# Four decoder layers on eight cores: the last three blocks of each expert stage go down tile by tile, with the first tile's statistics between, and the first tile's router products stand between the turns

## The chip, the cores and the metric

One Trainium2 chip, all 8 of its cores, each running the same program on its own data with no exchange between them. The metric is the device time in microseconds of the slowest core. A core has five engines with queues of their own: PE (TensorE, matmuls; its weight loads are the rows PEld), DVE (VectorE), ACT (ScalarE), POOL (GpSimd) and SP (SyncE, which here issues the DMAs). They meet only at semaphores.

## The reference, cut to what matters

Sixteen sequences of 128 tokens, 256 wide, float32 (`x` is 16 x 128 x 256; the context `ctx` is 16 x 128 x 64), go through four layers, each an attention and a feed-forward stage with a residual around each (below is one layer; four differ in heads, experts and weights):

```python
x = x + attention(layernorm(x), ctx)      # 16 or 32 heads, one of them with its own K/V and a causal mask
x = x + ffn(layernorm(x))
# ffn 0: softmax router, top 2 of 8 experts of 176, and a shared expert of 352
# ffn 1: sigmoid router, groups, top 8 of 32 experts of 128, and a shared expert of 256
# ffn 2: ternary weights (gate, up and down), an RMS norm of the hidden 1024
# ffn 3: sigmoid router, top 2 of 8 experts of 176, and a shared expert
# every expert: down(silu(gate(x)) * up(x)), weighted by the router
```

## The kernel before, in words

Each core holds two tiles (`NT = 2`) of 128 tokens in `X`, and works through the stages A0 (attention), wc (its output product), F0 (experts), A1, F1, wq (query product), A2, wout, F2, A3, F3. The order of the work on each engine is written out by hand: one function per engine runs through the stages in this order, and an engine takes its instructions strictly in that order, waiting at semaphores. Matmul operands are split in a high and a low float32r part, so a product is two or three matmuls; a plain float32 matmul shows as two records.

**Experts** (`experts`, PE from L1355, DVE from L1058). A stage is a loop over blocks of 128 hidden units: 14 in F0 and F3 (the `weighed` stages), 34 in F1, 8 in F2. `gate_up` (L1358) makes gate and up of a block for both tiles, ACT takes the SiLU (L747), DVE multiplies (`mul`, L1064) and, in F0 and F3, weighs the hidden units by the router (`weigh`, L1071). `down` (L1403) multiplies the block with its down weights some steps later: one matmul per tile, tile 0 then tile 1, and raises `dn`. In F0, F2 and F3 the downs of all blocks add up in PSUM, in bank 6 for tile 0 and bank 7 for tile 1; in F1 each block has its bank (4 or 5) and DVE adds it to `X` with the token's weight (`add`, L1091). In F0 and F3 the downs of blocks 11, 12 and 13 follow behind the last `gate_up`; in F2 the squares (L1436, for the RMS norm) and downs of blocks 5, 6 and 7 do.

At a stage's end DVE waits for the last down (L1138), in F2 also for the squares, from which it makes `R1` (L1142) and POOL a root `RI` (L609). It adds bank 6 to `X` for tile 0 (L1151, F2: L1148), takes its statistics (`stats`, L816: L819, L821, L823), then the same for tile 1. Each `VE` goes to POOL, which takes the root (`root`, L460), and DVE normalises with it (L827).

**Attention** (DVE from L1006, PE from L1253). The order of its steps is a list, `ORDER`. DVE first makes the queries of units 0 and 1 (`queries`, L964; both belong to tile 0), three instructions each: L827, L971, L978; PE turns them (step T, L1263) and multiplies them by the keys (step F, L1276), DVE takes maxima (L1019), and after the four F steps of unit 0 it makes the queries of unit 2, of tile 1. ACT copies their high parts (L658) in its own order. While PE waits for the first queries it runs 18 matmuls of 512 columns whose result nobody reads (`keep_clock`, L1191, called with `IDLE_ATT` at L1483 and L1495). In A1 POOL has this list: the roots of both tiles (L595), two causal masks (L449 to L456), two memsets of `VU_A`, a memset of `KS` of 4096 elements a partition (L479).

**Turns** (`turn`, PE L1203, DVE L843). Before F1 and F3 (`FIRST_TILE_EARLY`) tile 0 is normalised inside the attention (L1026) and turned while the last unit is still at DVE: PE transposes it (L1215), runs 2 filler matmuls, then for tile 1 another 6 (`IDLE_TURN`), waits for the normalised tile 1, and transposes it. ACT copies the high part (`high`, L646), DVE takes the low part (L853). `router` (L1220) multiplies both tiles with the router's weights, six matmuls each (L1229, L1232), into bank 5, at the head of the first `gate_up`; ACT's exponential (L718) reads them.

```python
                    if name not in ("wc", "wout") and t == (name in FIRST_TILE_EARLY):
                        keep_clock(IDLE_TURN[name], B[1], IDENTR[:], KS1["A0" if name == "F0" else "A1"][:, 0])
...
                    if name in FFN and (t == 0 or name == "F2"):
                        keep_clock(2, B[1], IDENTR[:], KS1["A0" if name == "F0" else "A1"][:, 0])
```

## Time and profile before

| | us |
|---|---|
| three runs | 343.61, 342.18, 343.05; median 343.05 |
| the profiled execution's own time | 341.98 |
| its span, slowest core (core 1) | 340.2 |
| spans of cores 0 to 7 | 336.5, 340.2, 336.3, 339.8, 339.3, 336.1, 338.3, 335.7 |
| their mean granted TensorE clock | 0.975, 0.965, 0.975, 0.965, 0.965, 0.985, 0.969, 0.978 |
| busy on core 1 | PE 307.8, PEld 252.5, DVE 201.4, ACT 160.5, POOL 150.2 |

The span runs from the first to the last instruction of a core; 1.8 us of the execution's time lie around it. A row of the timeline gives the start, the busy time, engine, line and operation, what it writes and reads, its count, and in brackets how long the engine was idle before it and what ended that. Starts are us from the span's start. A matmul's row starts a little behind the load of its weights, so PE's order is best read from the PEld rows.

### The profile page before, as it was taken

To read this page: it belongs to the slowest core of one execution; us is meant where nothing else is said; L and a number is where in the kernel's file an instruction comes from. 1 tells how busy PE (TensorE), PEld (TensorE's weight loads), DVE (VectorE), ACT (ScalarE), POOL (GpSimd) and SP (SyncE) were. 2 spreads that over 40 slices of the span, in tenths; PEclk is the share of its full clock that TensorE was granted. 3 is DMA by queue.
4 is the path that set the end of the run, shared out by engine and by line. 5 is a ranking of instruction groups with operands and counts; after the bars stand their busy time and mean duration, and the time that the engine had idled before them with its cause. 6 is when DMAs were issued, how large, how long until landed. Compare 5 with 4: busy or idle time off the path is not lost.

```text
span 340.2 us, 6264 instructions; the slowest of 8 cores (335.7 to 340.2 us)
## 1 busy us (share of the span) xinstructions
PE 307.8 (90%) x2139; PEld 252.5 (74%) x2139; DVE 201.4 (59%) x516; ACT 160.5 (47%) x335; POOL 150.2 (44%) x225
## 2 busy tenths in 40 slices
PE   7877999899689799999899999789799989889996
PEld 5635999795344499899788897567699745489995
DVE  5648656888674455467676677556544595353332
ACT  3693353721965434546554332375346177633310
POOL 4189734668252005599887864122000313003420
PEclk9997999999795979999999999999799999999999
DMA  6576133871141003456655564000000012002200
GB/s 157 152 199 174 66 92 71 237 188 33 31 123 33 1 2 112 136 168 186 173 171 157 165 204 144 2 0 2 0 2 1 3 46 79 0 2 72 84 3 31
DMA packets 21039, 29.77 MB, mean 88 GB/s; under 512 B 2832, under 2 KB 11408, under 8 KB 20880
## 3 DMA queue, kind: packets, MB, share of 16 engines
q1 hardware_dynamic: 21008, 29.37, 30.6%
q8 instruction: 18, 0.29, 0.4%
q14 instruction: 13, 0.11, 0.1%
HBM read 29.10 MB, written 0.26 MB: 86 GB/s over the span
## 4 chain that ended last, share of the span: by engine, by line
PE 62%; DVE 13%; POOL 9%; ACT 8%; issue 6%; DMA 1%; SPq 0%; DVEq 0%; ACTq 0%; POOLq 0%
PE B L1384 12%; PE B L1429 6%; PE B L1386 6%; POOL WL L508 5%; PE B L1427 5%; PE B L1194 4%; PE B L1300 4%; PE B L1285 3%; PE B L1263 3%; PE B L1276 3%; DVE QX L1019 2%; PE B L1381 2%; PE B L1331 2%; POOL QD L535 2%; DVE WL L1051 2%
## 5 line engine op out<-in xcount | busy, mean ns | idle before, releaser
L508 POOL TENSOR_TENSOR WL<-WS,WH 128x256 fp32r<-128x256 f32 x120 | 89.4, 770 | 85.0 <-ACT WH L626 85.0
L1384 PE MATMUL B<-XT,WH 128*128 128x256 f32 x496 | 110.3, 303 | 0.0
L1384 PEld LDWEIGHTS B<-XT,WH 128*128 128x128 f32 x496 | 83.0, 193 | 1.9 <-issue 0.4
L747 ACT ACTIVATE SIL<-B 128x256 f32<-128x256 f32 x70 | 26.8, 384 | 82.8 <-PE B L1384 79.8
L1386 PE MATMUL B<-XT,WL 128*128 128x256 f32 x248 | 65.3, 284 | 0.0
L1064 DVE TENSOR_TENSOR AV<-B,SIL 128x256 f32<-128x256 f32 x70 | 29.4, 421 | 43.0 <-PE B L1384 36.9
L1386 PEld LDWEIGHTS B<-XT,WL 128*128 128x128 f32 x248 | 48.1, 194 | 1.1
L1019 DVE TENSOR_REDUCE QX<-B 128x4 fp32r<-128x512 f32 x48 | 31.5, 688 | 20.9 <-PE B L1276 20.5
L1427 PE MATMUL B<-WD,AV 128*128 128x256 f32 x136 | 35.4, 383 | 3.8 <-DVE X L1091 3.7
L626 ACT CAST WH<-WS 128x512 fp32r<-128x512 f32 x62 | 37.9, 618 | 0.0
L693 ACT ACTIVATE EX<-B 128x512 f32<-128x512 f32 x48 | 29.1, 606 | 15.0 <-PE B L1285 10.4
L1194 PE MATMUL B<-KS_A,IDENTR 128*128 128x512 f32 (+1 forms) x123 | 33.6, 404 | 0.0
L460 POOL TENSOR_TENSOR RS<-VE,HALF 128x1 f32<-128x1 f32 x16 | 9.5, 591 | 47.8 <-DVE VE L823 47.8
L1427 PEld LDWEIGHTS B<-WD,AV 128*128 128x128 f32 x136 | 23.1, 189 | 7.5 <-issue 3.1
L1091 DVE SCALAR_TENSOR_TENSOR X<-B,WGT,X 128x256 f32<-128x256 f32 x64 | 27.7, 473 | 0.5 <-PE B L1427 0.3
L1429 PE MATMUL B<-WD,AV 128*128 128x256 f32 x112 | 27.4, 379 | 0.0
L1194 PEld LDWEIGHTS B<-KS_A,IDENTR 128*128 128x128 f32 x123 | 22.8, 202 | 3.5
L1285 PE MATMUL B<-QXT,KS_A 128*128 128x512 f32 x40 | 21.4, 534 | 4.4 <-ACT QXT L689 4.4
L1263 PE MATMUL B<-IDENT,QX 128*128 128x128 f32 x128 | 20.6, 287 | 3.9 <-DVE QX L978 1.6
L1300 PE MATMUL B<-EX,VU_A 128*32 128x128 f32 x384 | 22.0, 305 | 1.6 <-ACT EX L693 1.6
L1263 PEld LDWEIGHTS B<-IDENT,QX 128*128 128x128 f32 x128 | 15.4, 145 | 8.2 <-DVE QX L1019 2.9
L1429 PEld LDWEIGHTS B<-WD,AV 128*128 128x128 f32 x112 | 19.8, 190 | 1.9
(188 smaller groups left out, 472.3 us busy)
## 6 DMA issues: line engine op xcount, KB each, us to landing
WS<-wb SPq DMA_DIRECT2D x62, 256.0 KB, 3.0
WD<-wb SPq DMA_DIRECT2D x62, 128.0 KB, 2.8
QA<-qw SPq DMA_DIRECT2D x12, 256.0 KB, 3.9
LWRAW<-lw SPq DMA_DIRECT2D x1, 1072.0 KB, 9.5
X<-x SPq DMA_DIRECT2D x2, 128.0 KB, 3.1
out<-X SPq DMA_DIRECT2D x2, 128.0 KB, 1.8
BC<-bias_c SPq DMA_DIRECT2D x1, 128.0 KB, 10.2
CTX<-ctx SPq DMA_DIRECT2D x1, 64.0 KB, 2.2
```

Of the source, the lines that this page charges most:

```text
L508: last = nc.gpsimd.tensor_tensor(WL[:, idx % RING, cols], WS[:, idx % RAW, cols], WH[:, idx % RING, cols].bitcast(F32), ALU.subtract)
L626: nc.scalar.copy(WH[:, idx % RING], WS[:, idx % RAW]).then_inc(S.whi, 1)
L1019: nc.vector.tensor_reduce(maxima, of_step, AX, ALU.max).then_inc(S.mx, 1)
L1064: nc.vector.tensor_tensor(AV[:, n % HELD], B[2 + n % 2][:, 0:T], SIL[:, n % 3], ALU.mult).then_inc(S.mul, 1)
L1194: nc.tensor.matmul(bank[:, 0:of.shape[1]], by, of, start=True, stop=True)
L1263: last = nc.tensor.transpose(bank[:, tokens(j)], QX[:, n, tokens(j)].bitcast(F32), IDENT[:])
L1285: last = nc.tensor.matmul(B[2 + s % 2][:], KS1[a.keys][:, n, tokens(s)], QXT2[:, n % 2], start=True, stop=True)
L1300: last = nc.tensor.matmul(B[6 + n % 2][bass.ts(j, STRIP), tokens(s)], values_of, EX[:, (q0 + s) % 4, tokens(j)], start=True, stop=True, sk ...
L1384: last = nc.tensor.matmul(bank[:, 0:T], WH[:, k, at], x, start=first, stop=final)
L1386: nc.tensor.matmul(bank[:, 0:T], WL[:, k, at], x, start=False, stop=False)
L1427: last = nc.tensor.matmul(B[4 + n % 2][:, bass.ts(t, D)], hidden, WD[:, idx % RING], start=True, stop=True)
L1429: last = nc.tensor.matmul(B[6 + t][:, 0:D], hidden, WD[:, idx % RING], start=i == 0, stop=i == f.n - 1)
```

## The change

DVE's ends of F0, F2 and F3 are cut in two, `finish(f, 0)` and `finish(f, 1)`. The first waits for a new semaphore `half`, which PE raises when tile 0's last down is made; PE takes the last three blocks for tile 0, then for tile 1 (`last_downs`). Tile 1's end, with its statistics, goes into the next attention, behind the queries of units 0 and 1. In F1 the last two blocks are added tile by tile, with the tile's statistics behind. Before F1 and F3 the router's six products of tile 0 take the place of the 2 fillers behind tile 0's transposes, and write bank 3; the first up product into bank 3 waits for the exponential.

```diff
+        def router_bank(name):
+            return B[3 if name in FIRST_TILE_EARLY else 5]
+        def down_bank(i):
+            return B[4 + i % 2]
...
-                    of_all = B[5][:, 0:NT * n].rearrange("p (t n) -> p t n", t=NT)
+                    of_all = router_bank("F1" if f is F1 else "F3")[:, 0:NT * n].rearrange("p (t n) -> p t n", t=NT)
...
-            def attention(a, to_stats=None):
+            def attention(a, to_stats=None, before=None):
                 dve.wait_ge(S.qpad, a.index + 1)
                 for n in range(2):
                     queries(a, n)
+                if before is not None:
+                    finish(before, 1, a.stats)
...
                 if f is F1:
-                    for i in range(f.n - LAG - 1, f.n):
-                        add(i)
-                    dve.wait_ge(S.y, f.n)
+                    add(f.n - LAG - 1)
+                    dve.wait_ge(S.y, f.n - LAG)
                     for t in range(NT):
+                        for i in range(f.n - LAG, f.n):
+                            dve.wait_ge(S.dn, f.step + i + 1)
+                            last = nc.vector.scalar_tensor_tensor(out=X[:, t], in0=down_bank(i)[:, bass.ts(t, D)],
+                                                                  scalar=WGT[:, t, i - 2:i - 1], in1=X[:, t], op0=ALU.mult, op1=ALU.add)
+                            if i < f.n - 1:
+                                link(last)
+                        last.then_inc(S.xhalf, 1)
+                        dve.wait_ge(S.xhalf, t + 1)
                         stats(to_stats, t)
                     return
-                dve.wait_ge(S.dn, f.step + f.n)
                 if f is F2:
                     dve.wait_ge(S.ss, f.n)
...
+                finish(f, 0, to_stats)
+
+            def finish(f, t, to_stats):
+                at = NT * (F0, F2, F3).index(f) + t
+                if t:
+                    dve.wait_ge(S.dn, f.step + f.n)
+                else:
+                    dve.wait_ge(S.half, at // NT + 1)
+                if f is F2:
+                    dve.wait_ge(S.rms, t + 1)
+                    done = nc.vector.scalar_tensor_tensor(out=X[:, t], in0=B[6 + t][:, 0:D], scalar=RI[:, t:t + 1],
+                                                          in1=X[:, t], op0=ALU.mult, op1=ALU.add)
+                else:
+                    done = nc.vector.tensor_tensor(X[:, t], B[6 + t][:, 0:D], X[:, t], ALU.add)
+                done.then_inc(S.acc, 1)
+                if to_stats:
+                    dve.wait_ge(S.acc, at + 1)
+                    stats(to_stats, t)
...
-            attention(ATT["A1"], 3)
+            attention(ATT["A1"], 3, F0)
...
-            attention(ATT["A3"], 7)
+            attention(ATT["A3"], 7, F2)
             turn("F3")
             experts(F3)
+            finish(F3, 1, None)
...
                     last.then_inc(S.ln_t, 1)
-                    if name in FFN and (t == 0 or name == "F2"):
+                    if t == 0 and name in FIRST_TILE_EARLY:
+                        router(name, 0)
+                    elif name in FFN and (t == 0 or name == "F2"):
                         keep_clock(2, B[1], IDENTR[:], KS1["A0" if name == "F0" else "A1"][:, 0])
...
                     if i == 0 and f is not F2:
-                        router(name)
+                        router(name, *range(name in FIRST_TILE_EARLY, NT))
...
                             ge(pe, S.mul, n - 1)
+                            if i == 1 and name in FIRST_TILE_EARLY:
+                                pe.wait_ge(S.ep, f.route + 1)
...
+                def last_downs():
+
+                    for t in range(NT):
+                        for i in range(f.n - 1 - LAG, f.n):
+                            n = f.step + i
+                            if f is F2:
+                                if t == 0:
+                                    squares(i)
+                                    pe.wait_ge(S.al, i + 1)
+                                w, res = WQ[:, bass.ds(N_GU + i * D, D)], B[6 + t][:, 0:D]
+                                nc.tensor.matmul(res, AH[:, n % 3, tokens(t)], w, start=False, stop=False)
+                                last = nc.tensor.matmul(res, AL[:, n % 3, tokens(t)], w, start=False, stop=i == f.n - 1)
+                            else:
+                                idx = f.w + i
+                                if t == 0:
+                                    pe.wait_ge(S.sw, routed_at(f, i) + 1)
+                                    pe.wait_ge(DSEM[idx % RING], 16 * (idx // RING + 1))
+                                last = nc.tensor.matmul(B[6 + t][:, 0:D], AV[:, n % HELD, tokens(t)], WD[:, idx % RING],
+                                                        start=False, stop=i == f.n - 1)
+                            if t:
+                                last.then_inc(S.dn, 1)
+                        if t == 0:
+                            last.then_inc(S.half, 1)
...
-                    if f is not F2:
+                    if weighed(f) and i >= f.n - 1 or f is F2 and i >= f.n:
+                        if i == (f.n - 1 if weighed(f) else f.n):
+                            last_downs()
+                    elif f is not F2:
                         for b in downs_of_step(f, i):
                             down(b)
```

## Rows read from the trace of the kernel before

**Rows 1.** The page's first line.

```profile
span 340.2 us, 6264 instructions; the slowest of 8 cores (335.7 to 340.2 us)
```

**Rows 2.** The chain of waits, core 1: start, us, what.

```profile
74.89 4.20 PE B L1194 x18
```

**Rows 3.** Timeline of core 1, the end of F0 and the first queries of A1.

```profile
72.02 2.47 PEld L1429 LDWEIGHTS B<-WD,AV 128*128 128x128 f32 x12
72.79 0.42 DVE L1071 TENSOR_TENSOR AV<-B,AV 128x256 f32<-128x256 f32 x1
74.51 4.14 PEld L1194 LDWEIGHTS B<-KS_A,IDENTR 128*128 128x128 f32 x18
74.92 0.42 DVE L1151 TENSOR_TENSOR X<-B,X 128x256 f32<-128x256 f32 x1 [1.11 <-PE B L1429]
76.06 0.15 DVE L823 TENSOR_SCALAR VE<-MV 128x1 f32<-128x1 f32 x1
76.30 0.55 POOL L460 TENSOR_TENSOR RS<-VE,HALF 128x1 f32<-128x1 f32 x1 [1.32 <-DVE VE L823]
77.35 0.35 DVE L827 TENSOR_SCALAR XN<-X,MV,RS 128x128 f32<-128x128 f32 x1
78.70 0.59 PEld L1263 LDWEIGHTS B<-IDENT,QX 128*128 128x128 f32 x4
```

**Rows 4.** Timeline, A1: `VE`, memset, unit 2's query; the last two rows are core 0's.

```profile
77.26 0.15 DVE L823 TENSOR_SCALAR VE<-MV 128x1 f32<-128x1 f32 x1
81.63 3.52 POOL L479 MEMSET KS<- 128x4096 f32 x1
83.30 1.93 DVE L827 TENSOR_SCALAR XN<-X,MV,RS 128x128 f32<-128x128 f32 x1
85.26 0.30 ACT L658 CAST QX<-XN 128x128 fp32r<-128x128 f32 x1 [3.26 <-DVE XN L827]
77.58 0.15 DVE L823 TENSOR_SCALAR VE<-MV 128x1 f32<-128x1 f32 x1
81.95 3.51 POOL L479 MEMSET KS<- 128x4096 f32 x1
```

**Rows 5.** Timeline of core 1, the turn before F1.

```profile
115.51 1.70 PEld L1194 LDWEIGHTS B<-KS_A,IDENTR 128*128 128x128 f32 x8
115.82 0.37 ACT L646 CAST XT<-B 128x256 fp32r<-128x256 f32 x1 [1.03 <-PE B L1215]
117.30 0.41 DVE L853 TENSOR_TENSOR XT<-B,XT 128x256 fp32r<-128x256 f32 x1
118.05 0.41 DVE L827 TENSOR_SCALAR XN<-X,MV,RS 128x256 f32<-128x256 f32 x1 [0.34 <-POOL RS L460]
118.52 0.20 PEld L1215 LDWEIGHTS B<-IDENT,XN 128*128 128x128 f32 x2 [1.30 <-DVE XN L827]
118.69 0.19 PEld L1229 LDWEIGHTS B<-LW,XT 128*128 128x128 f32 x1
118.80 0.19 PEld L1232 LDWEIGHTS B<-LW,XT 128*128 128x128 f32 x1
```

**Rows 6.** Timeline of core 1, the end of F1.

```profile
209.35 0.73 PEld L1427 LDWEIGHTS B<-WD,AV 128*128 128x128 f32 x4 [0.25 <-issue]
209.54 1.85 DVE L1091 SCALAR_TENSOR_TENSOR X<-B,WGT,X 128x256 f32<-128x256 f32 x4 [0.31 <-PE B L1427]
```

**Rows 7.** Timeline of core 1, the end of F2 and the first queries of A3.

```profile
264.02 0.43 DVE L1077 TENSOR_TENSOR AL<-AV,AH 128x256 fp32r<-128x256 f32 x1 [0.50 <-ACT AH L755]
265.32 4.05 PEld L1194 LDWEIGHTS B<-KS_A,IDENTR 128*128 128x128 f32 x18
265.64 0.22 DVE L1142 TENSOR_SCALAR R<-B 128x1 f32<-128x1 f32 x2 [1.19 <-PE B L1411]
269.00 0.35 DVE L827 TENSOR_SCALAR XN<-X,MV,RS 128x128 f32<-128x128 f32 x1
270.15 0.42 PEld L1263 LDWEIGHTS B<-IDENT,QX 128*128 128x128 f32 x4 [0.79 <-issue]
270.48 0.29 DVE L978 TENSOR_TENSOR QX<-XN,QX 128x128 fp32r<-128x128 f32 x1
```

**Rows 8.** Timeline of core 1, the turn before F3 and the end of F3.

```profile
300.35 0.41 DVE L827 TENSOR_SCALAR XN<-X,MV,RS 128x256 f32<-128x256 f32 x1 [0.33 <-POOL RS L460]
300.81 0.20 PEld L1215 LDWEIGHTS B<-IDENT,XN 128*128 128x128 f32 x2 [1.29 <-DVE XN L827]
337.03 0.76 DVE L1151 TENSOR_TENSOR X<-B,X 128x256 f32<-128x256 f32 x2 [1.71 <-PE B L1429]
```

**Rows 9.** Windows, early F1, core 1, then core 0; behind the parentheses PEclk.

```profile
120.00:124.00 4.00, 4.00 (x23) 4.00 (x23) 1.69 (x7) 1.89 (x3) 0.00 (x0) 0.57 0.00 0
120.00:124.00 4.00, 4.00 (x33) 3.89 (x32) 3.37 (x23) 0.85 (x3) 0.00 (x0) 1.00 0.00 0
```

More of the change, by code:

```diff
@@ L218 @@
     "axn qh qhi qlo tq q1 f mx rq q2 st ex pv ot tb rd on o qpad "
-    "w0 w1 w2 w3 d0 d1 d2 d3 d4 d5 d6 d7 whi wlo wlo_dve gate gu sil mul wb ah al dn y ones sq ss ms rms acc "
+    "w0 w1 w2 w3 d0 d1 d2 d3 d4 d5 d6 d7 whi wlo wlo_dve gate gu sil mul wb ah al dn y ones sq ss ms rms acc half xhalf "
     "ld_q0 ld_q1 group q_a q_g q_sum q_s q_d q_m q_r q_k q_out"
@@ L1143, in experts @@
                                                 ALU.mult, ALU.add).then_inc(S.ms, 1)
-                for t in range(NT):
-                    at = NT * (F0, F2, F3).index(f) + t
-                    if f is F2:
-                        dve.wait_ge(S.rms, t + 1)
-                        done = nc.vector.scalar_tensor_tensor(out=X[:, t], in0=B[6 + t][:, 0:D], scalar=RI[:, t:t + 1],
-                                                              in1=X[:, t], op0=ALU.mult, op1=ALU.add)
-                    else:
-                        done = nc.vector.tensor_tensor(X[:, t], B[6 + t][:, 0:D], X[:, t], ALU.add)
-                    done.then_inc(S.acc, 1)
-                    if to_stats:
-                        dve.wait_ge(S.acc, at + 1)
-                        stats(to_stats, t)
+                finish(f, 0, to_stats)
[15 more added lines that the diff above has]
+                    stats(to_stats, t)
             nc.vector.memset(XT[:, 0].bitcast(F32), 1.0)
@@ L1216, in turn, with router @@
                     last.then_inc(S.ln_t, 1)
-                    if name in FFN and (t == 0 or name == "F2"):
+                    if t == 0 and name in FIRST_TILE_EARLY:
+                        router(name, 0)
+                    elif name in FFN and (t == 0 or name == "F2"):
                         keep_clock(2, B[1], IDENTR[:], KS1["A0" if name == "F0" else "A1"][:, 0])
-            def router(name):
+            def router(name, *tiles):
                 n, at = LIN_N[ROUTER[name]], LIN_AT[ROUTER[name]]
-                for t in range(NT):
-                    res = B[5][:, bass.ts(t, n)]
+                for t in tiles:
+                    res = router_bank(name)[:, bass.ts(t, n)]
                     for part in range(2):
@@ L1232, in router @@
                                 nc.tensor.matmul(res, x, LW[:, 1, w], start=False, stop=False, skip_group_check=True)
-                last.then_inc(S.ln_mm, 1)
+                if t == NT - 1:
+                    last.then_inc(S.ln_mm, 1)
             def product(name):
@@ L1421, in down @@
                         ge(pe, S.y, i - 1)
-                        if i == 1:
-                            pe.wait_ge(S.ep, f.route + 1)
                     for t in range(NT):
```

## The prediction

> **What bounds the kernel now.** I read the page first: a span of 340.2 us on the slowest core [rows 1]. The execution took 341.98 us, the median run 343.05; my sum is made on 341.98 and carried to the median, 1.07 us higher. Then the chain of waits: it runs through PE nearly all the way, and what matters here is that it also runs through PE's filler, 18 matmuls whose result nobody reads, ahead of A1 [rows 2]. Then the timeline of the five places that the change touches. In all of them the question is the same: does the stage behind wait for DVE's ends and statistics, which the change speeds up, or for something that it leaves or lengthens?
>
> **End of F0, queries of A1 [rows 3, 4].** PE loads weights for the last six downs from 72.02 to 74.49 without a gap (12 records, 0.206 us each), the filler from 74.51 to 78.65, and the first queries at 78.70: no idle time. DVE's queries of unit 0 began at 77.35 and were ready in time; PE's filler sets this hand-over, with DVE 0.3 to 0.4 us in front.
>
> New order. Tile 0 needs blocks 11 and 12, four loads, until 72.02 + 0.83 = 72.85, then block 13, which DVE has weighed at 72.79 + 0.42 = 73.21; PE sees it at 73.27. The old order came to block 13 only at 73.67. So PE stalls 0.42 us, ends its downs at 74.91 and turns the first queries at 79.12: **0.42 us later**. What DVE gains: its end of tile 0 began 0.43 us behind PE's last load (74.49 to 74.92); now tile 0's last load ends at 73.68, so the end starts at 74.11, `VE` comes 1.14 later at 75.25, the root takes the 0.24 + 0.55 us that it took from 76.06, and the normalised query starts at 76.08 instead of 77.35. These 1.27 us are hidden behind the filler: worth nothing.
>
> What comes behind costs more. The end of tile 1 now stands behind two queries. Both take 1.77 us in the undisturbed case (269.00 to 270.77 [rows 7]), so it starts at 77.85, and tile 1's `VE` at 78.99 instead of 77.26, 1.73 later. POOL's list starts from this one: root, masks, memsets, and 4.37 us after `VE` the memset of `KS`, 3.52 us long [rows 4]. DVE's query of unit 2 starts at 83.30 and takes 1.93 us instead of the 0.35 that the same instruction takes at 77.35: it ends at 85.23, 0.08 us behind the memset's end at 85.15. So a memset in progress holds this DVE instruction back. ACT, in order, waits 3.26 us for it (85.26), and PE's scores wait for ACT. New: the memset runs from 78.99 + 4.37 = 83.36 to 86.88, DVE asks at 83.30 + 0.42 = 83.72, inside it, and ends at 86.96 instead of 85.23: **+1.73 us** (it holds the 0.42). If the memset had not begun yet, the 1.58 us of stall would fall away: 83.72 + 0.35 = 84.07, which is 1.16 before 85.23. The ends of this term are -1.16 and +1.73; I take the upper, as the race has 0.36 us to spare.
>
> The Trainium skill, SBUF — State Buffer, section "Who interferes with whom", says that DVE's two-port modes and GpSimd lock a shared pair of ports and that the one that issues first keeps it for its whole instruction. By this rule the loser changes with the order, and the lower end is what the rule gives when DVE is first; the trace shows only the case with the memset first.
>
> **Turns before F1 and F3 [rows 5, 8].** Before: 8 filler loads from 115.51 to 117.21 (0.213 each), 1.30 us idle, transposes of tile 1 at 118.52 as soon as DVE has it (118.05 + 0.41). The six router products of tile 0 start at 118.69, 0.11 apart, and fill the time in which ACT and DVE split tile 1: they were hidden, so moving them gains nothing. New: they stand ahead of the 6 fillers, and the last two wait for DVE's low part of tile 0 (117.30 + 0.41 = 117.71). PE resumes at 117.77, ends them at 117.99, the fillers at 117.99 + 6 x 0.213 = 119.27, and turns tile 1 there instead of at 118.52: **+0.77 us**, in F1 and again in F3, whose rows repeat the pattern (normalised tile at 300.76, transposes 0.05 later). The wait for the exponential stands a whole block later than the products; it has over 2 us of cover and costs nothing. Bank 3 was free by then.
>
> **End of F1 [rows 6].** DVE's last four adds run from 209.54 to 211.39, 0.46 each; PE's last down is loaded at 210.08, so the fourth is not earlier than about 210.5. The new order puts block 32's add of tile 1 behind that point instead of before it, one add more on the way to the two statistics that both turns wait for: +0.47, and two links of 0.05 to 0.08 more: **+0.55**. Tile 0's earlier statistics gain nothing, as DVE normalises tile 0 only after tile 1's.
>
> **End of F2, queries of A3 [rows 7].** Here DVE is late: the filler ends at 265.32 + 4.05 = 269.37, the queries are turned at 270.15, 0.78 later. The squares now end before the last downs, so `R1` starts just behind DVE's last low part (264.45), at some 264.7 instead of 265.64, and with the wait for tile 1's statistics gone the queries start at 267.5 instead of 269.00. PE waits 0.1 us more for that low part, so its filler ends at 269.5, and the turn comes there: **-0.6 us** of the 1.5 that DVE gains; the filler is late next. POOL has only short memsets here.
>
> **End of F3 [rows 8].** The same stall of 0.42 for block 13 (the pattern of F0), against one add of 0.38 less behind the last down (0.76 for two at 337.03). **0.0**; the output's first half leaves early, the second sets the end.
>
> **Sum.** 1.73 + 0.77 + 0.55 - 0.6 + 0.77 = +3.2 us: 345.2 for the profiled execution, 346.3 on the median. A1, F1, A2 and F3 go on as chains that start from the shifted instruction (weights are loaded well ahead), so I carry the shifts whole; absorbed by other waits at best by half, which gives 344.7.
>
> **Clock.** PE's granted clock falls to its lower level (1.2 GHz) after thin stretches. In early F1 core 1 has 0.57 where core 0 has 1.00, with 23 weight loads against 32 in the same 4 us [rows 9]; that is 4 x 0.43 = 1.7 us. The new turns hold PE idle for about 0.7 us (until ACT's copy of tile 0 at 115.82 + 0.37), 1.1 and, for tile 1's copy, 0.7 us where it was idle once for 1.3 [rows 5], and A1's wait grows. A dip more on the slowest core costs 1.7 us, one less gives 1.7 back. I take none and keep both in the range.
>
> The Trainium skill, TensorE: Matmul & The Clock Gate, section Part 1, says that throttled is the default and activity releases it. By that rule the thinner turns would cost one such dip more, and the sum would be 4.9.
>
> **Rivals.** (a) *DVE wins the race for the memset.* It needs POOL 0.36 us later or DVE earlier by that. Then A1's term is -1.16 and the sum +0.3: 343.4. For it: POOL's spacing might stretch where it meets DVE. Against: core 0 has the same 4.37 (77.58 to 81.95 [rows 4]). Chance 0.12. (b) *One more dip of the clock*: 348.0. For it: thinner PE work; against: the dips come on some cores only, and the slowest core had one in F1 already. 0.2. (c) *The filler does not hold*: PE starts the queries when DVE has them. Then A1's turn comes at 77.1 (76.08 and the 0.93 + 0.05 us that unit 0 needs), 1.6 earlier, DVE asks for unit 2 at 81.7, ahead of the memset, and ends at 82.05, 3.2 earlier; A3 gives its 1.5; with +2.1 from the turns and F1: -2.6, 340.5, **faster**. It decides from the point where the first queries of A1 start before about 78.3. Against it: PE's loads follow each other without a gap [rows 3], and PE takes its queue in order. Unless the filler ran shorter, this cannot be; 0.07. (d) *Shifts are absorbed*, half of the sum: 344.7. 0.1. (e) The change does what it says in PE's order without doubt; that it does nothing to time (343) has 0.03. The forecast keeps 0.48.
>
> **How the numbers follow.** A measurement of this kernel tells about 0.5%, 1.7 us, from no change: below 341.3 is faster, above 344.8 slower. Slower: the forecast, (b) and a little of (d): 0.72. Same: (a), most of (d), (e): 0.19. Faster: (c) and a dip less together with (a): 0.09. The range runs from 343.6, above (a) and (c), to 348.6, above (b), and leaves out some 0.2; the forecast's own is 345.2 to 347.4.
>
> **What would show it.** Right: PE's stall of some 0.4 us ahead of block 13's first down in F0 and F3; the first queries of A1 without idle time behind the filler; DVE's L827 of unit 2 over 3 us long beside the memset; tile 1's transposes directly behind the 6 fillers in both turns; in A3 the queries directly behind the filler and 0.6 us nearer to F2's end. Wrong: that L827 at 0.35 us in A1 (then (a)); queries in A1 ahead of 78.3 (then (c)); a total over 348 with granted clocks below 0.965 (then (b)).

## The result and the profile after

The changed kernel takes 353.14 us (median of four runs, 353.06 to 353.43) against 342.62 (four runs, 340.40 to 343.61) for the kernel before: ratio 1.0299, 95% interval 1.0255 to 1.0343. It is slower, as forecast, but by 10.5 us where 3.2 were forecast, and 4.5 us above the upper end of the range. The profiled execution took 353.43 us. Times in this document are medians of all executions, while ratios and their intervals leave out those in which the cores of a die ran longer at a lower clock, so a ratio can differ by up to 0.2% from the quotient of two medians.

The page's first line, to be read against [rows 1], and then the list of cores:

```profile
span 351.5 us, 6260 instructions; the slowest of 8 cores (345.3 to 351.5 us)
```

```profile
core 0: 345.3 us, clock 0.960
core 1: 347.9 us, clock 0.956
core 2: 351.5 us, clock 0.932
```

Before, these three had 336.5 at 0.975, 340.2 at 0.965 and 336.3 at 0.975. So every core is longer, and every core's mean granted clock is lower. To see where, I cut the span at the starts of DVE's `VE` instructions (one for each layer norm and tile, the instruction of the second row in the fence on F1's end below). The starts taken are those of tile 1's `VE` ahead of F0, tile 0's in A1, tile 1's ahead of F1, behind F1 and ahead of F2, tile 0's in A3 and tile 1's ahead of F3; each row is the difference of two of them, and the last that of the span's end and the last start. "Clean" is a core whose stage shows no low clock beyond what all cores share.

| Stage | before, clean | before, slowest core (1) | after, core 0 | after, slowest core (2) |
|---|---|---|---|---|
| F0, to tile 0's `VE` | 41.4 | 41.42 | 41.14 | 40.52 |
| A1, to the turn before F1 | 38.6 | 41.17 | 41.56 | 44.19 |
| F1, to its end | 94.09 | 95.62 | 97.40 | 99.59 |
| A2 with its turn | 33.0 | 33.39 | 33.66 | 33.68 |
| F2, to tile 0's `VE` | 20.29 | 21.42 | 20.10 | 20.03 |
| A3 | 31.87 | 31.87 | 32.39 | 32.43 |
| F3, to the span's end | 40.65 | 40.67 | 44.33 | 45.76 |

Two things stand out. A1, F1 and F3 each lose some 3 to 4 us, and F3, forecast at +0.8, loses 3.7 on seven cores (against a clean core) and 5.1 on core 2. Cores 2, 4 and 6, with 44.2 to 44.3 in A1, have a low clock there that cores 1 and 3 had before too (41.15 against 38.6). Between the two slowest cores the rows differ by 10.6 us in sum: A1 +3.0, F1 +4.0, F3 +5.1, F0 -0.9, F2 -1.4, the rest +0.9; 0.7 more lies ahead of the first row.

**End of F0 and A1.** The timeline of core 0, PE's weight loads:

```profile
72.73 0.74 PEld L1480 LDWEIGHTS B<-WD,AV 128*128 128x128 f32 x4
73.98 1.59 PEld L1480 LDWEIGHTS B<-WD,AV 128*128 128x128 f32 x8 [0.51 <-DVE AV L1079]
75.60 4.15 PEld L1215 LDWEIGHTS B<-KS_A,IDENTR 128*128 128x128 f32 x18
79.80 0.59 PEld L1287 LDWEIGHTS B<-IDENT,QX 128*128 128x128 f32 x4
```

Four loads, a stall of 0.51 us (0.42 forecast) for block 13's weighed product, the other eight, the filler, and the queries directly behind it, as in [rows 3]. Then POOL and DVE of core 0, against [rows 4]:

```profile
83.89 3.51 POOL L485 MEMSET KS<- 128x4096 f32 x1
```

```profile
79.58 0.15 DVE L829 TENSOR_SCALAR VE<-MV 128x1 f32<-128x1 f32 x1
84.39 3.09 DVE L833 TENSOR_SCALAR XN<-X,MV,RS 128x128 f32<-128x128 f32 x1
87.59 0.29 DVE L984 TENSOR_TENSOR QX<-XN,QX 128x128 fp32r<-128x128 f32 x1
```

The memset starts 4.31 us behind tile 1's `VE` (4.37 before), DVE asks 0.50 us after it started, and is held until 0.08 us behind the memset's end. So an instruction that takes 0.35 us alone takes 3.09.

**The turns.** PE's loads in the turn before F1, core 0, against [rows 5]:

```profile
115.49 0.25 PEld L1236 LDWEIGHTS B<-IDENT,XN 128*128 128x128 f32 x2
116.44 0.19 PEld L1252 LDWEIGHTS B<-LW,XT 128*128 128x128 f32 x1 [0.70 <-ACT XT L652]
...
117.96 0.40 PEld L1252 LDWEIGHTS B<-LW,XT 128*128 128x128 f32 x2 [1.00 <-DVE XT L859]
118.24 2.25 PEld L1215 LDWEIGHTS B<-KS_A,IDENTR 128*128 128x128 f32 x6
120.59 0.22 PEld L1236 LDWEIGHTS B<-IDENT,XN 128*128 128x128 f32 x1
...
122.16 0.19 PEld L1252 LDWEIGHTS B<-LW,XT 128*128 128x128 f32 x1 [0.92 <-issue]
```

The order is the forecast one. The time is not: six filler loads take 2.25 us where the sum had 6 x 0.213 = 1.28. The windows of core 1 in the same stretch show why (the column behind the parentheses is PEclk):

```profile
116.00:118.00 2.00, 0.65 (x5) 0.52 (x4) 1.79 (x7) 0.37 (x1) 0.29 (x1) 0.92 0.03 8
118.00:120.00 2.00, 1.99 (x6) 1.70 (x7) 0.41 (x1) 0.00 (x0) 0.26 (x1) 0.50 0.00 0
...
126.00:128.00 2.00, 2.00 (x12) 2.00 (x12) 1.06 (x6) 0.15 (x1) 0.00 (x0) 0.52 0.00 0
128.00:130.00 2.00, 2.00 (x19) 2.00 (x18) 1.15 (x9) 0.61 (x2) 0.00 (x0) 1.00 0.00 0
```

From just before 118 to nearly 128 the clock is at its lower level, 1.2 GHz, through the rest of the turn and F1's first blocks. Over the whole stretch from 114 to 130, core 1 before and after:

```profile
114.00:130.00 16.00, 14.34 (x99) 13.31 (x92) 8.85 (x42) 4.88 (x10) 1.78 (x3) 0.89 0.03 10
114.00:130.00 16.00, 13.29 (x71) 11.65 (x72) 5.95 (x27) 3.98 (x8) 0.55 (x1) 0.68 0.01 2
```

Seven cores now have 0.68 there and core 0 has 0.89; before, cores 1, 3 and 6 had 0.89 and the other five 1.00. In the turn before F3, core 0 of the kernel before had:

```profile
298.00:312.00 14.00, 14.00 (x108) 13.51 (x108) 6.64 (x27) 5.55 (x13) 2.86 (x4) 1.00 0.20 56
```

Core 0 now has:

```profile
300.00:302.00 2.00, 1.09 (x7) 1.00 (x8) 1.57 (x6) 0.00 (x0) 0.55 (x1) 1.00 0.00 0
302.00:304.00 2.00, 2.00 (x7) 1.42 (x7) 0.20 (x1) 0.00 (x0) 0.00 (x0) 0.60 0.00 0
304.00:306.00 2.00, 1.45 (x8) 1.08 (x6) 0.42 (x1) 0.37 (x1) 0.00 (x0) 0.50 0.00 0
306.00:308.00 2.00, 2.00 (x10) 2.00 (x11) 0.91 (x6) 1.42 (x2) 0.00 (x0) 0.50 0.00 0
308.00:310.00 2.00, 2.00 (x15) 2.00 (x14) 0.62 (x5) 0.43 (x2) 0.00 (x0) 0.69 0.00 0
```

PE is idle for 0.70 and 1.00 us between 299 and 301.5, and for 0.92 once more, from 304.1 to 305.1; the fall comes behind the first two. All eight cores have such a low stretch here now; before, cores 6 and 7 alone had one.

**End of F1.** DVE, core 0:

```profile
211.84 0.48 DVE L1145 SCALAR_TENSOR_TENSOR X<-B,WGT,X 128x256 f32<-128x256 f32 x1 [0.50 <-PE B L1451]
213.04 0.15 DVE L829 TENSOR_SCALAR VE<-MV 128x1 f32<-128x1 f32 x1
213.11 0.99 DVE L1145 SCALAR_TENSOR_TENSOR X<-B,WGT,X 128x256 f32<-128x256 f32 x2
214.82 0.15 DVE L829 TENSOR_SCALAR VE<-MV 128x1 f32<-128x1 f32 x1
```

Two adds of tile 1 stand behind tile 0's statistics. From the start of A2's filler to the transposes are 3.98 us (211.36 to 215.34), against 3.29 before (core 1, 210.11 to 213.40): +0.69.

**A3.** PE, core 4, against [rows 7]:

```profile
271.74 4.05 PEld L1215 LDWEIGHTS B<-KS_A,IDENTR 128*128 128x128 f32 x18
275.84 0.59 PEld L1287 LDWEIGHTS B<-IDENT,QX 128*128 128x128 f32 x4
```

The gap of 0.79 us ahead of the queries is gone. Tile 0's `VE` stands earlier, and A3 is longer by 0.5 counted from it. F2 and A3 together take 52.46 to 52.80 here, against 52.16 on the clean cores before and 53.29 on the slowest: every core of the changed kernel has a stretch at the lower clock somewhere between 244 and 253, where five of eight had one before. Without that stretch they take 51.74, as cores 4 to 7 of e1 (below) show, whose F2 and A3 have the same instructions.

### The profile page after: what moved, and what is told of

Same layout as the page of the kernel before. It is cut to its first block, busy times and chain, and to the rows that moved or that the text cites. A ratio compares the mean times of both kernels' runs of the same rounds, so it can differ in the third digit from the quotient of the medians.

```text
span 351.5 us, 6260 instructions; the slowest of 8 cores (345.3 to 351.5 us)
## 1 busy us (share of the span) xinstructions
PE 316.2 (90%) x2135; PEld 258.9 (74%) x2135; DVE 203.0 (58%) x516; ACT 160.6 (46%) x335; POOL 150.0 (43%) x225
## 4 chain that ended last, share of the span: by engine, by line
PE 63%; DVE 13%; POOL 8%; ACT 7%; issue 6%; DMA 1%; SPq 0%; DVEq 0%; ACTq 0%; POOLq 0%
PE B L1410 12%; PE B L1412 6%; PE B L1215 6%; POOL WL L514 5%; PE B L1451 5%; PE B L1453 5%; PE B L1324 4%; PE B L1309 4%; PE B L1287 3%; PE B L1300 3%; PE B L1407 2%; DVE QX L1027 2%; PE B L1355 2%; POOL QD L541 2%; DVE WL L1059 2%
## 5 line engine op out<-in xcount | busy, mean ns | idle before, releaser
L1410 PE MATMUL B<-XT,WH 128*128 128x256 f32 x496 | 113.0, 308 | 0.0
L1410 PEld LDWEIGHTS B<-XT,WH 128*128 128x128 f32 x496 | 85.3, 198 | 1.9 <-issue 0.4
L1412 PE MATMUL B<-XT,WL 128*128 128x256 f32 x248 | 66.9, 290 | 0.0
L1072 DVE TENSOR_TENSOR AV<-B,SIL 128x256 f32<-128x256 f32 x70 | 29.4, 421 | 45.5 <-PE B L1410 40.5
L1412 PEld LDWEIGHTS B<-XT,WL 128*128 128x128 f32 x248 | 49.5, 200 | 1.1
L1451 PE MATMUL B<-WD,AV 128*128 128x256 f32 x136 | 35.4, 383 | 3.8 <-DVE X L1099 3.4
L1451 PEld LDWEIGHTS B<-WD,AV 128*128 128x128 f32 x136 | 23.2, 189 | 7.4 <-issue 3.1
L1099 DVE SCALAR_TENSOR_TENSOR X<-B,WGT,X 128x256 f32<-128x256 f32 x60 | 25.9, 473 | 0.1
L1453 PE MATMUL B<-WD,AV 128*128 128x256 f32 x88 | 21.9, 379 | 0.0
L652 ACT CAST XT<-B 128x256 fp32r<-128x256 f32 x14 | 5.1, 371 | 34.5 <-PE B L1236 34.5
```

Source lines behind the costliest of these rows:

```text
L1072: nc.vector.tensor_tensor(AV[:, n % HELD], B[2 + n % 2][:, 0:T], SIL[:, n % 3], ALU.mult).then_inc(S.mul, 1)
L1410: last = nc.tensor.matmul(bank[:, 0:T], WH[:, k, at], x, start=first, stop=final)
L1412: nc.tensor.matmul(bank[:, 0:T], WL[:, k, at], x, start=False, stop=False)
L1451: last = nc.tensor.matmul(B[4 + n % 2][:, bass.ts(t, D)], hidden, WD[:, idx % RING], start=True, stop=True)
L1453: last = nc.tensor.matmul(B[6 + t][:, 0:D], hidden, WD[:, idx % RING], start=i == 0, stop=i == f.n - 1)
```

## The experiments

Each was compared with the kernel before on its own chip; ratios can be compared across chips, times can't (the kernel before had 343.81 us for e1 to e4, 343.27 for e5 to e8, 347.17 for e9 to e11 and 346.65 for e12). My theory from the rows above: the clock in the two turns costs most of the 10.5 us, the collision with the memset about 1.7 to 3, F1's extra add 0.7. The rival: the products' new place and its waits cost by themselves, whatever the clock.

### Halves of the change

**e1_router_back**: the change without the router part (all six products back in the first block of the feed-forward, bank 5, the full filler between the tiles).

```diff
-                    if t == 0 and name in FIRST_TILE_EARLY:
-                        router(name, 0)
-                    elif name in FFN and (t == 0 or name == "F2"):
+                    if name in FFN and (t == 0 or name == "F2"):
...
-                        router(name, *range(name in FIRST_TILE_EARLY, NT))
+                        router(name, *range(NT))
```

> The changed kernel with its router part undone: both tiles' router products stand at the head of the first gate_up again, in bank 5, and the 2 fillers behind tile 0's transposes are back. Theory T (the turns): the two turns cost most of the +10.5 us. From the changed trace, F1 took 95.6 to 98.2 us between tile 1's statistics ahead of it and tile 0's behind it, against 93.35 undisturbed, and F3 to the end 44.3 against 40.65: together up to 8.5 us, in which the granted clock is at its lower level on every core. With the part undone these two go back to 93 to 95 and 40.7, and the time to 345 to 346. Rival A (the start of A1): the 1.7 us longer wait of PE in A1, behind the memset, brings the low clock that lasts into F1, and the turns themselves cost only the 0.8 us each of the forecast: then this kernel stays at 351 or above.

**e2_router_only**: the kernel before with that part alone.

```diff
-                    if name in FFN and (t == 0 or name == "F2"):
+                    if t == 0 and name in FIRST_TILE_EARLY:
+                        router(name, 0)
+                    elif name in FFN and (t == 0 or name == "F2"):
```

> The kernel before with the router part alone (tile 0's six products between the turns, in place of 2 fillers, bank 3). Theory T: +7 to +8.5 us over the kernel before, 350 to 351, with tile 1's transposes behind 6 fillers that take 0.43 us each instead of 0.21, and F3 to the end at 44.3. Rival A: +1.5 us, 344.1, with fillers of 0.21 us, as nothing in A1 is touched here.

e1: 345.23 against 343.81, ratio 1.0055 (1.0021 to 1.0090). e2: 350.51, ratio 1.0207 (1.0186 to 1.0227), +6.7 us. Together 8.1 of 10.5; the 2.4 us that only both halves together cost are not explained. In e1 F3 takes 40.49 to 40.58 on all eight cores, as before the change (40.65); PEclk is 1.00 from 298 to 312 on core 0. In e2 it takes 42.97 to 45.7, and early F1 of core 0 is at 0.50 in every window from 118 to 126. So most of the loss belongs to the router products.

F1 is less simple. Without the router part it takes 96.35 us on cores 0 to 3 of e1, not the 94.8 of a clean core with the extra add: all eight cores have PEclk 0.89 from 114 to 130, a low stretch of 3.4 us, which five of eight did not have before. The router part alone (e2) gives all eight cores one too, of 3.4 to 10.2 us. So either half is enough for a low stretch in early F1, and the router part is what makes it long.

### The memset of KS

**e3_memset_late**: the change, with POOL held until DVE has written the high part of unit 2's query.

```diff
+                pool.wait_ge(S.qh, ATT["A1"].unit + 3)
                 nc.gpsimd.memset(KS2[:].bitcast(F32), 0.0).then_inc(S.pad, 1)
```

> The changed kernel with one wait more: POOL starts the memset of KS2 (4096 elements a partition, A1) only when DVE has written the query of unit 2. It separates the collision from the rest. If the memset in progress is what holds DVE's L833 of unit 2 for 3.09 us, that instruction takes 0.35 us here, ACT and PE go on 2.7 us earlier than in the changed kernel, and the time falls by about 2.7 us, to 350.4. If DVE is slow there for another reason (its own reads), the instruction stays at 3 us, or the wait moves the stall to another place, and the time stays within 0.5 us of 353.1.

348.69 us, ratio 1.0156 (1.0103 to 1.0209). DVE's instruction is back at its length, and the memset starts behind it:

```profile
84.35 0.34 DVE L834 TENSOR_SCALAR XN<-X,MV,RS 128x128 f32<-128x128 f32 x1
```

```profile
85.00 3.51 POOL L486 MEMSET KS<- 128x4096 f32 x1 [1.04 <-DVE QX L978]
```

A1 takes 37.94 to 38.8 instead of 41.56 to 44.3. The collision cost 3.6 us of A1 on a clean core, more than the 2.75 for which DVE is held. The rest fits a stretch at the lower clock behind PE's wait for that query, which is gone in e3. Core 0 from 86 to 96, before, in the change and in e3:

```profile
86.00:96.00 10.00, 7.34 (x42) 4.83 (x47) 6.81 (x12) 9.21 (x17) 4.36 (x5) 0.83 0.20 54
86.00:96.00 10.00, 5.31 (x23) 3.78 (x24) 7.32 (x13) 8.11 (x16) 3.44 (x4) 0.66 0.09 26
86.00:96.00 10.00, 7.39 (x53) 4.42 (x53) 6.18 (x11) 9.34 (x18) 7.71 (x7) 1.00 0.28 79
```

The ratio falls by 0.0143 (4.9 us) where 2.7 us were expected. The kernel before paid a part of it as well:

**e7_before_memset_late**: the kernel before with the same line.

```diff
+                pool.wait_ge(S.qh, ATT["A1"].unit + 3)
```

> The kernel before with the held memset alone. Its stall at unit 2's query (1.93 us instead of 0.35) goes: A1 1.6 us shorter on every core, -1.6 us against the kernel before, unless the shift moves a low clock to another stage: then between -1.6 and +1.

340.92 against 343.27, ratio 0.9917 (0.9895 to 0.9938); A1 36.65 on six cores instead of 38.6, 2.0 us for a stall of 1.58 and the low stretch behind it. One line, on the kernel before, is worth 0.8%. But its F1 takes 95.6 on all cores, and its F3 42.1 to 42.6 us on six cores instead of 40.65: low stretches that stood there on three and on two cores before. What decides which cores have them stays open.

### The turns

**e4_filler_first**: the change, with all 8 fillers directly behind tile 0's transposes, then tile 0's products, then tile 1's transposes.

```diff
                     if t == 0 and name in FIRST_TILE_EARLY:
+                        keep_clock(2 + IDLE_TURN[name], B[1], IDENTR[:], KS1["A1"][:, 0])
                         router(name, 0)
...
-                    if name not in ("wc", "wout") and t == (name in FIRST_TILE_EARLY):
+                    if name not in ("wc", "wout") and t == 0 and name not in FIRST_TILE_EARLY:
```

> The changed kernel with the order within the turns before F1 and F3 changed: all 8 fillers (as many as the kernel before has there) stand directly behind tile 0's transposes, then tile 0's router products, then tile 1's transposes. It tells the place of the products from the place of the fillers. Theory T, in its form that PE waits with nothing to do for ACT's copy and DVE's low part and then makes fillers that tile 1 waits for: tile 1's transposes follow DVE at once again, the 0.8 us each go, and with PE busy from tile 0's transposes on the clock does not fall ahead of them; 345 to 347.5 (the upper end if the time behind tile 1's transposes, which now has no products of tile 0 in it, is thin enough for a drop). If it is the missing products behind tile 1's transposes that bring the low clock, it stays at 350 or above.

346.13, ratio 1.0082 (1.0052 to 1.0111): the products still stand early, but 7 us of the change's 10.5 are gone. F3 takes 40.54 to 40.86 on five cores and 41.9 to 42.2 on three. The early place as such costs nothing there; this speaks against the rival. In F1, 96.4 on cores 0 to 3, it is where e1 is.

**e8_no_turn_filler**: the change, without the six fillers of each of the two turns.

```diff
-    IDLE_TURN = {"F0": 13, "F1": 6, "wq": 13, "F2": 13, "F3": 6}
+    IDLE_TURN = {"F0": 13, "F1": 0, "wq": 13, "F2": 13, "F3": 0}
```

> The changed kernel with no fillers in the turns before F1 and F3 (6 each before tile 1's transposes are left out). It parts the cost of the turns in the place of the fillers and the clock. Place: tile 1's transposes then follow DVE at once (1.3 us behind VE instead of 2.6), 0.8 us for each turn plus the 0.5 to 1.3 us that the fillers take longer at the low clock. Clock: PE does even less here, so the low clock comes all the same and F3 to the end stays above 42 instead of 44.3 (40.65 undisturbed). Sum: 353.1 less 2 x 2.1, 349. If the fillers' place were the whole cost, F3 would be back at 40.7 and the time at 345.

347.52, ratio 1.0121 (1.0089 to 1.0153). Tile 1 is turned at once (in F1 at 118.27 instead of 120.59), and F3 takes 43.05 to 43.6. Taking the filler away, which the low clock had stretched, gives 0.7 to 1.3 us there; the low clock itself stays, as expected. The forecast time, 349, is a ratio of 1.019 on the first chip, so the gain is larger than forecast. F3's turn on core 0:

```profile
300.00:302.00 2.00, 1.14 (x4) 0.65 (x4) 0.72 (x2) 0.17 (x1) 0.55 (x1) 0.64 0.00 0
302.00:304.00 2.00, 1.65 (x8) 1.68 (x9) 0.42 (x1) 0.39 (x2) 0.00 (x0) 0.50 0.04 8
304.00:306.00 2.00, 2.00 (x11) 2.00 (x11) 0.91 (x6) 1.67 (x2) 0.00 (x0) 0.50 0.00 0
```

**e9_gaps_filled**: the change, with 3 fillers ahead of PE's wait for ACT's part of tile 0 and 4 ahead of its wait for DVE's, in the same order otherwise.

```diff
+                        if t == 0 and name in FIRST_TILE_EARLY:
+                            keep_clock((3, 4)[part], B[1], IDENTR[:], KS1["A1"][:, 0])
                         pe.wait_ge((S.ln_hi, S.ln_lo)[part], turn_at(name) + t + 1)
```

> The changed kernel with 7 fillers more in each turn before F1 and F3, put only where PE has nothing to do: 3 ahead of the wait for ACT's copy of tile 0, 4 ahead of the wait for DVE's low part. The products and the 6 fillers stay where the change puts them. It parts the cost of place from the cost of the clock, from the other side than leaving the 6 fillers out. If idle PE time in the turn is what brings the low clock: the 6 fillers take 0.21 us each again, tile 1's transposes are late by 0.8 us only, F3 to the end is 41.4 on most cores (44.3 in the changed kernel), and the time is 353.1 less 4 to 6, 347 to 349. If the low clock comes from what stands behind tile 1's transposes, F3 stays at 43 or more and the time at 351 or above.

348.00 against 347.17, ratio 1.0040 (1.0018 to 1.0063). F3 takes 41.50 to 41.57 on all eight cores. PE's loads and windows of core 0 in that turn:

```profile
303.19 0.54 PEld L1215 LDWEIGHTS B<-KS_A,IDENTR 128*128 128x128 f32 x3
303.92 0.19 PEld L1254 LDWEIGHTS B<-LW,XT 128*128 128x128 f32 x1 [0.20 <-ACT XT L652]
...
304.36 0.77 PEld L1215 LDWEIGHTS B<-KS_A,IDENTR 128*128 128x128 f32 x4
305.44 0.30 PEld L1254 LDWEIGHTS B<-LW,XT 128*128 128x128 f32 x2 [0.31 <-DVE XT L859]
```

```profile
304.00:306.00 2.00, 2.00 (x12) 1.56 (x12) 1.56 (x6) 0.00 (x0) 0.55 (x1) 1.00 0.00 0
306.00:308.00 2.00, 1.55 (x8) 1.03 (x6) 0.15 (x2) 0.37 (x1) 0.00 (x0) 1.00 0.00 0
308.00:310.00 2.00, 1.90 (x16) 1.93 (x17) 1.16 (x6) 1.04 (x2) 0.00 (x0) 1.00 0.00 0
```

This is the cleanest reading of the study: more work, the same order, the two waits shortened from 0.70 and 1.00 to 0.20 and 0.31 us, the third gap still 0.76, and F3 falls from 44.33 to 41.5. So 2.8 us of F3's 3.7 are the clock, and the 0.85 that is left is the term of the sum (0.77).

The turn before F1 is clean too, on all eight cores (loads 0.12 apart from 121.55 on core 2). Core 1 from 114 to 130, to be read against the 0.89 and 0.68 above:

```profile
114.00:130.00 16.00, 14.32 (x114) 11.85 (x113) 8.33 (x39) 5.66 (x13) 0.55 (x1) 1.00 0.01 3
```

Here even the short low stretch of e1 is gone. The ratio is down by 2.6 points, 9 us, where I had forecast 4 to 6; that the time itself lies at 348, as forecast, is the slower chip's doing and luck. F1 still takes 98.4 to 100.2: from about 130 on its windows show 0.81, for 4 to 15 us at a time (0.82 on average from 132 to 140 on core 2, where e5 on another chip has 1.00). Such stretches stand on all cores of e9 to e12 and on cores 4 to 7 of e1 to e4, with the old order of the turn too (e10: F1 97.0 to 99.9), and in no core of e5 to e8, of the change or of the kernel before in their profiled executions. What brings them stays open, and with it F1's share of the clock's cost on one and the same chip.

**e10_f1_tail**: the kernel before with the new end of F1 alone.

```diff
-                    for i in range(f.n - LAG - 1, f.n):
-                        add(i)
-                    dve.wait_ge(S.y, f.n)
+                    add(f.n - LAG - 1)
+                    dve.wait_ge(S.y, f.n - LAG)
                     for t in range(NT):
+                        for i in range(f.n - LAG, f.n):
```

> The kernel before with its end of F1 alone changed: the adds of the last two blocks tile by tile with the tile's statistics behind them. By the changed trace PE's first transposes of the query product come 4.0 us behind the start of PE's fillers at F1's end instead of 3.3: +0.7 us (the forecast had 0.55). From tile 1's statistics ahead of F1 to those behind it 94.6 to 94.8 where it was 94.09, and 33.4 instead of 32.95 to the next at most if the clock dips there. Rival: the earlier statistics of tile 0 let PE start earlier and it is 0 or a gain.

347.26 against 347.17, ratio 1.0019 (0.9993 to 1.0045), that is +0.7 us with an interval from -0.2 to +1.6: in line with the +0.69 of the trace, and with nothing. The forecast of 94.6 to 94.8 us for F1 can't be read on this chip (97.0 to 99.9, see e9).

### Towards a better kernel

**e5_tails_memset_late**: the change with the router part undone (e1), F1's end undone and the memset held (e3). What is left of it are the ends of F0, F2 and F3.

```diff
-                    add(f.n - LAG - 1)
-                    dve.wait_ge(S.y, f.n - LAG)
+                    for i in range(f.n - LAG - 1, f.n):
+                        add(i)
+                    dve.wait_ge(S.y, f.n)
                     for t in range(NT):
```

> The changed kernel with its router part undone, its end of F1 as before, and POOL's memset of KS2 held until DVE has written unit 2's query: what is left of the change are the ends of F0, F2 and F3 tile by tile. The turns' theory says that these ends are harmless or small gains once the memset is out of the way: A1 is 1.2 us shorter than in the kernel before (its own stall of 1.6 is gone, the downs wait 0.4), F2 to A3 0.4 us shorter (the statistics come 1.0 earlier, the filler eats 0.5 of it), F3's end 0.1: -1.7 us against the kernel before. Rival (the clock): the lower clock that all cores of the run with the router part undone had at the start of F1 (96.35 us there against 94.09 undisturbed before, of which only 0.55 is the extra add) is there again and eats 1.5 of it: +-0.

340.16 against 343.27, ratio 0.9898 (0.9876 to 0.9920), 3.5 us where 1.7 were forecast. A1 takes 37.94 on four cores (40.9 on core 0), F1 95.6 on seven, F3 40.5 on five.

**e6_fewer_fillers**: e5 with 9 fillers ahead of A1 and 13 ahead of A3 instead of 18.

```diff
-    IDLE_START, IDLE_KEYS, IDLE_ATT = 9, 3, 18
+    IDLE_START, IDLE_KEYS, IDLE_ATT = 9, 3, {"F0": 9, "F2": 13}
```

> The same as the one above with fewer fillers at the two starts of attention: 9 instead of 18 ahead of A1, 13 instead of 18 ahead of A3. If it is the filler that holds the first queries, as the forecast said, they are turned 2.0 us earlier in A1 and 0.9 to 1.0 us earlier in A3, with DVE just ahead of PE: -2.9 us against the kernel above. Rival: the clock falls because PE does less ahead of the queries (granted clock under 1.00 in the first 8 us of A1 or A3): 0 or slower.

340.24, ratio 0.9904 (0.9887 to 0.9922). A3 takes 31.43 instead of 32.42 on all cores, and A1 37.02 on its best core but up to 40.6 on others: the gain is there by stage and gone in the sum. The rival that I had named fits: between 84 and 94 all eight cores are at the lower clock for 3.4 us or more, in e5 three are.

**e11_a3_filler**: e5 with 13 fillers ahead of A3 alone.

```diff
-    IDLE_START, IDLE_KEYS, IDLE_ATT = 9, 3, 18
+    IDLE_START, IDLE_KEYS, IDLE_ATT = 9, 3, {"F0": 18, "F2": 13}
```

> The tails alone with the held memset, and 13 instead of 18 fillers ahead of A3 (18 stay ahead of A1). The run with 9 and 13 had A3 1.0 us shorter on every core (31.43 against 32.42), and no gain in sum, as more cores had a low clock in F2 or F3. If that came from A1's missing fillers, this kernel keeps the 1.0 us: 1.0 below the tails with the held memset. If it is chance where the stages fall, or A3's missing fillers bring a low clock to F3 (42.0 against 40.55), it is within 0.5 us of it.

343.68 against 347.17, ratio 0.9901 (0.9874 to 0.9928); A3 31.43 again, the ratio no better than e5's. With 18 fillers ahead of A1 the low stretch in A1 is back to four cores, but the 1.0 us is not kept in the sum.

**e12_tails_turn11**: e5 with 11 fillers instead of 6 in the turns before F1 and F3.

```diff
-    IDLE_TURN = {"F0": 13, "F1": 6, "wq": 13, "F2": 13, "F3": 6}
+    IDLE_TURN = {"F0": 13, "F1": 11, "wq": 13, "F2": 13, "F3": 11}
```

> The tails with the held memset (the kernel that was 1.0% faster than before), with 11 instead of 6 fillers ahead of tile 1's transposes in the turns before F1 and F3. The 5 more (1.1 us) fit in the 1.3 us in which PE waits there for tile 1, so they delay nothing. If idle PE time in the turns is what brings the low clock, its share there shrinks: F1, 95.6 us on seven of eight cores of that run, is 94.1 again, and F3, 42.0 on three of eight, is 40.5: 1 to 2 us less than without them, 1.3 to 1.6% below the kernel before. If the low clock in the turns does not hang on that gap, the time is as without them, 0.99 of before.

342.39 against 346.65, ratio 0.9869 (0.9823 to 0.9914), the best of the study, though its interval overlaps e5's. The low stretches of both turns are gone on all eight cores (1.00 in every window from 112 to 126, and none at 0.50 in F3's turn), where e5 had one in F1 on seven and in F3 on three; F3 takes 40.6 on six cores. F1, forecast at 94.1, takes 96.1 to 99.2, with the stretches at 0.81 that e9's chip has too.

## Why the prediction was right or wrong

**Right:** the sign, and the terms for A1, for the products' place and for the ends of F1 and F2. PE stalled ahead of block 13 (0.42 us forecast, 0.51 measured). The filler holds the first queries of A1, so rival (c) fell. POOL's memset wins the race: DVE's request came 0.50 us behind its start (0.36 forecast), and took 3.09 us, so rival (a) fell. e3 turns the order round, and the price goes with it. A1's term was +1.73; F0 and A1 together went from 80.04 to 82.09 on clean cores, +2.05. F1's end was forecast at +0.55 and is +0.69 in the trace (e10's +0.7 can't be told from nothing). A3 was forecast at -0.6; by e1's clean cores it is -0.42, and in the changed kernel a low stretch that all its cores have hides it. F3's end was put at 0.0, and e1's F3 is 0.1 shorter than before. The products' place was put at +0.77 in each turn (its own figures give 119.27 - 118.52 = 0.75); e9, which takes the low clock away, leaves +0.85 in F3.

The Trainium skill, SBUF — State Buffer, "Who interferes with whom", says that a DVE instruction in a two-port mode and GpSimd lock each other out, and that the one that issues first keeps the shared ports for its whole instruction. The trace agrees with the second part: DVE was released 0.08 us behind the memset, and in e3, where it came first, it was not held. That this instruction runs in such a mode is not shown by any run.

**Wrong: the step "Clock".** The prediction named the new gaps (0.7, 1.1 and 0.7 us; measured 0.70, 1.00 and 0.92), priced a dip at 1.7 us from [rows 9], and then wrote "I take none". The runs show a low stretch in both turns, on every core, and none in either turn, on any core, once filler stands in the first two gaps (e9). In F3 it costs 2.8 us (44.33 against e9's 41.5), and 1.4 more on core 2. In F1 core 0 has 97.40 against 94.09; less 0.77 and 0.69 that is 1.85, and the other cores, of which three had had one dip of 1.5 before, took 2.2 to 2.6 more than core 0. With the place's 2 x 0.8 the two turns come to 6.3 us for core 0, and to 8.3 for the new slowest core against the old one (1.6 + 2.8 + 1.4, and 99.59 - 95.62 - 0.77 - 0.69 = 2.5 in F1). The router part alone is 6.7 in e2, and 2.4% or 8.4 us from e1 to the change. F1's 1.85 on core 0 is not the router part's alone: e1 has 1.5 of it without that part, so there the part adds 1.0 us on core 0 and 3.2 to 3.6 on cores 1 to 3.

Rival (b) had the right cause and two wrong sizes: one dip on one core instead of two on all, and 1.7 us instead of 2.8. The row of [rows 9] holds a low stretch of 3.4 us; the new one lasts some 10 us before F1 on seven cores (118 to 128 on core 1) and 3.4 on core 0, and before F3 6.8 us on seven cores and 10.2 on core 2, worked out from the windows. It holds the filler, which it stretches on top (2.25 for 1.28 us), the router products and the first blocks. The term "6 x 0.213" was worked out at the higher level, for a stretch that had just been thinned.

The rule that I had weighed there spoke for the dip. The Trainium skill, TensorE: Matmul & The Clock Gate, Part 1, has the throttled clock as the default, released by activity. By it I had put the sum at 4.9 us, nearer to 10.5 than 3.2, and still with one dip only. By that rule the turns before, with filler where the new order waits, kept the clock, and the trace agrees: in F3's turn the clock stays at 1.00 on six of eight cores of the kernel before and on all of e1 and e9, and is at 0.50 on all eight of the change.

Why "the dips come on some cores only" misled me: that was so before because the old turn held a single gap of 1.3 us behind 1.7 us of filler [rows 5]. The new one puts two gaps of 1.7 us together ahead of all filler. Where all cores run the same order, a gap that is enough for one core can be enough for all. The third gap is not the cause, as e9 keeps 0.76 us of it at 1.00. That the sum of the first two decides, and not one of them, is argued and was not tried.

## What to carry to other kernels

Filler is placed, not counted: when an order is changed around a wait, look at where PE's idle time will stand, and put filler ahead of the wait rather than behind the work that follows it (e9 and e4 against the change: 2.6% and 2.2%). Price a gap in a thin stretch by the longest low-clock stretch that the trace has, on all cores at once, and work out neighbouring terms at the lower level too. A long memset on POOL is worth a look at what DVE does beside it: one wait moved it out of the way for 0.8% here.

## What the runs showed of the hardware that was not expected

- Gaps on PE of 0.70 and 1.00 us, with four short router products between them, brought the clock to its lower level, in the turn before F3 on all eight cores (44.28 to 45.76 us of F3 each); with 0.20 and 0.31 us it stayed at 1.00 there (41.50 to 41.57 us).
- In early F1 of the changed kernel, core 0 was back at 1.00 at about 122 and core 1 at 128, behind the same work: low stretches of 3.4 and 10.2 us, and 97.40 against 99.95 us for F1.
- e7's F3 took 42.1 to 42.6 us on six cores where two had 42.1 before, with no instruction of F3 or of its turn changed; A1 ended 2 us earlier. The cause stays open.
- Some chips have windows at 0.81 in the dense middle of F1, on all four cores of a die or on both dies, and others have none with the same kernel's instructions there (e5 and e11).
- A memset of 128 x 4096 on POOL (3.51 us) held DVE's 128 x 128 tensor_scalar for 3.09 us, though the two touch different tiles; the 128 x 512 `TENSOR_REDUCE` before it ran beside the memset's start. In e3 a 128 x 128 `TENSOR_TENSOR` with both inputs in SBUF started 0.02 us ahead of the memset, ran beside it and took its usual 0.29 us.
